# Layer norm pieces and one output sum in other slots, and a PSUM ring that runs on over step boundaries

## What was changed

The statistics of row tiles 1 and 3 move from slots 38 and 53 to 35 and 55, the normalisations of row tiles 1 and 3 from 44 and 58 to 43 and 60, and GpSimd's powers to slots 28, 37, 47 and 56, ahead of the mask of the same slot. The output sum that stood in slot 17 goes to slot 18. The `ps1` bank of an item is its number in the ring modulo 3: before, the number within the step; after, the number over all steps. 74 is not a multiple of 3, so before the change the first two items of a step used the banks that the last two but one and the last item of the step before had used, and waited for them.

```diff
-STATS_AT, RSTD_AT, NORM_AT = (26, 38, 46, 53), (27, 39, 47, 54), (30, 44, 50, 58)
+STATS_AT, RSTD_AT, NORM_AT = (26, 35, 46, 55), (28, 37, 47, 56), (30, 43, 50, 60)
...
-        last_turn_bank = RING.index(("c", 3, -1)) % 3
+        last_turn_bank = (B * len(RING) + RING.index(("c", 3, -1))) % 3
...
-        def bank1(item):
+        def bank1(k, item):
 
-            return ps1[:, RING.index(item) % 3, :]
+            return ps1[:, (k * len(RING) + RING.index(item)) % 3, :]
...
             def step(k, parity):
                 for u in range(SLOTS):
+                    if u in RSTD_AT: form_rstd(k + 1, RSTD_AT.index(u))
                     b, n = pass2(k, u)
                     if have(b) and on_gpsimd(b, n):
                         mask(b, n)
                     if u == 8 and k - 2 != LAST: add_bo(k - 2, 2)
                     if u == 12 and k - 2 != LAST: add_bo(k - 2, 3)
-                    if u in RSTD_AT: form_rstd(k + 1, RSTD_AT.index(u))
...
-                    if u % 4 == 1:
+                    if u % 4 == 1 and u != 17 or u == 18:
 
                         T = (u // 4 - 1) % 16
...
             def wait_bank1(k, item):
 
-                at = RING.index(item)
-                before = [(k, i) for i in reversed(range(at))] + [(k - 1, i) for i in reversed(range(at, len(RING)))]
-                for kb, i in before:
-                    if i % 3 != at % 3:
-                        continue
+                at = k * len(RING) + RING.index(item) - 3
+                while at >= 0:
+                    kb, i = divmod(at, len(RING))
+                    at -= 3
                     if RING[i][0] == "s":
```

More of the change, by code:

```diff
@@ L442, in step @@
                             act.wait_ge(ln_done, due(4 * b + g))
-                        item = bank1(("s", (u - 1) % SLOTS))
+                        item = bank1(k if u else k - 1, ("s", (u - 1) % SLOTS))
                         nc.scalar.activation(item, item, ACT.Exp, scale=-1.0,
@@ L493, in step @@
                                 act.wait_ge(qkv_done, due(12 * k))
-                            nc.scalar.activation(hT_hi[:, :, P * n:P * n + P], bank1((kind, n, rel)).rearrange("p (t q) -> p t q", q=P),
+                            nc.scalar.activation(hT_hi[:, :, P * n:P * n + P], bank1(k, (kind, n, rel)).rearrange("p (t q) -> p t q", q=P),
                                                  ACT.Relu).then_inc(h_hi_done, 1)
@@ L498, in step @@
                             act.wait_ge(m_turned, due(2 * b + n + 1))
-                            turned = bank1((kind, n, rel)).bitcast(BF16)
+                            turned = bank1(k, (kind, n, rel)).bitcast(BF16)
                             act.wait_ge(vector_masked, due(vector_before(64 * (b - 1) + 48 + 8 * n + 8)))
@@ L560, in take_turn @@
                     nc.vector.scalar_tensor_tensor(
-                        out=hT_lo[:, :, P * n:P * n + P], in0=bank1((kind, n, rel)).rearrange("p (t q) -> p t q", q=P), scalar=0.0,
+                        out=hT_lo[:, :, P * n:P * n + P], in0=bank1(k, (kind, n, rel)).rearrange("p (t q) -> p t q", q=P), scalar=0.0,
                         in1=hT_hi[:, :, P * n:P * n + P].bitcast(F32), op0=ALU.max, op1=ALU.subtract
@@ L566, in take_turn @@
                     dve.wait_ge(c_in, due(32 * (4 * b + n)))
-                    nc.vector.tensor_copy(c_rows[:], bank1((kind, n, rel))[0:32, 0:P]).then_inc(c_rows_done, 1)
+                    nc.vector.tensor_copy(c_rows[:], bank1(k, (kind, n, rel))[0:32, 0:P]).then_inc(c_rows_done, 1)
             def split_weight(n):
@@ L607, in step @@
                         dve.wait_ge(scores1, due(64 * b + n + 1))
-                        nc.vector.tensor_tensor_reduce(bank1(("s", u)), bank1(("s", u)), bias_q[:, qt, :], -SCALE, 3.0e38,
+                        nc.vector.tensor_tensor_reduce(bank1(k, ("s", u)), bank1(k, ("s", u)), bias_q[:, qt, :], -SCALE, 3.0e38,
                                                        ALU.add, ALU.min, neg_max[:, g % 2, col:col + 1]
@@ L766, in turn @@
                     return
-                bank = bank1((kind, n, rel))
+                bank = bank1(k, (kind, n, rel))
                 wait_bank1(k, (kind, n, rel))
@@ L821, in step @@
                         wait_bank1(k, ("s", u))
-                        nc.tensor.matmul(bank1(("s", u)), q_stack[0:STACK, g, j, P * qt:P * qt + P],
+                        nc.tensor.matmul(bank1(k, ("s", u)), q_stack[0:STACK, g, j, P * qt:P * qt + P],
                                          k_stack[0:STACK, g, j, :], start=True, stop=True).then_inc(scores1, 1)
```

## What the kernel has to compute

```python
h = jnp.maximum(_layernorm(x, axis=-1), 0.0)
q, k, v = (heads(h @ W + b) for W, b in ((Wq, bq), (Wk, bk), (Wv, bv)))
scores = jnp.einsum('bhqd,bhkd->bhqk', q, k) / math.sqrt(32)
scores = jnp.where(adj[:, None] == 0, -jnp.inf, scores)
out = jnp.einsum('bhqk,bhkd->bhqd', jax.nn.softmax(scores, axis=-1), v)
x = x + out.transpose(0, 2, 1, 3).reshape(b, s, 512) @ Wo + bo
```

## Baseline

| | |
|---|---|
| time, median of 3 runs | 1663.86 us (1663.39 to 1666.87) |
| the profiled execution's own time | 1666.74 us |
| its span | 1664.9 us |
| TensorE matmul busy | 1602.4 us, 96% |
| VectorE busy | 1440.1 us, 86% |
| ScalarE busy | 1457.6 us, 88% |
| GpSimd busy | 709.9 us, 43% |
| chain that ended last, by engine | PE 83%, DVE 6%, ACT 4%, issue 4% |

### Profiler output for the unedited kernel

The page is one execution under the profiler, slowest core; times in us unless marked ns, Lnnn a source line. Parts: engine busy times, 40 slices in busy tenths (PEclk is TensorE's granted clock), DMA queues, the critical chain, the costliest instruction groups (busy, mean ns, idle before and its releaser), DMA issues.

```text
span 1664.9 us, 27600 instructions
## 1 busy us (share of the span) xinstructions
PE 1602.4 (96%) x7745; PEld 1030.2 (62%) x7745; DVE 1440.1 (86%) x3504; ACT 1457.6 (88%) x3500; POOL 709.9 (43%) x641
## 2 busy tenths in 40 slices
PE   6799999999999999999999999999999999999987
PEld 4556666666666666666666666666666666666643
DVE  4889889888888989889898889989889898888885
ACT  3699899989999989899988998989898989999994
POOL 2044443543443544444453443544443443443442
PEclk9799999999999999999999999999999999999998
DMA  6434343433434344343433434344343434433320
GB/s 208 104 91 114 96 119 87 122 90 114 117 89 126 86 122 115 96 116 90 121 91 116 120 90 120 88 122 112 96 118 84 123 92 118 119 84 104 90 75 26
DMA packets 117168, 175.17 MB, mean 105 GB/s; under 512 B 30861, under 2 KB 32921, under 8 KB 117017
## 3 DMA queue, kind: packets, MB, share of 16 engines
q1 hardware_dynamic: 112536, 171.83, 37.8%
q10 hardware_dynamic: 4480, 1.58, 0.4%
HBM read 54.79 MB, written 16.78 MB: 43 GB/s over the span
## 4 chain that ended last, share of the span: by engine, by line
PE 83%; DVE 6%; ACT 4%; issue 4%; SPq 2%; DMA 1%; ACTq 0%; DVEq 0%
PE psP L758 37%; PE ps L822 16%; PE psO L852 13%; PE ps L834 13%; ACT ps L444 2%; DVE ps L608 2%; SPq L233 2%; PE ps L772 2%; DVE probs L622 1%; PE ps L778 1%; ACT bias_k L501 1%; ACT probs L484 1%; ACT keep_k L503 1%; DVE neg_max L608 0%; DMA q_stack<-part_hi 0%
## 5 line engine op out<-in xcount | busy, mean ns | idle before, releaser
L608 DVE CUSTOM_DVE_ANT_0 ps<-ps,bias_q 128x512 f32<-128x512 f32 x1024 | 708.6, 693 | 174.3 <-PE ps L822 167.1
L359 POOL TENSOR_TENSOR probs<-probs,keep_k 128x512 int32<-128x512 int32 x438 | 565.4, 1311 | 678.3 <-ACT probs L484 676.7
L444 ACT ACTIVATE ps<-ps,neg_max 128x512 f32<-128x512 f32 x1024 | 685.1, 669 | 115.2 <-DVE neg_max L608 92.9
L484 ACT ACTIVATE probs<-ps 128x512 f32<-128x512 f32 x1024 | 618.4, 604 | 16.8 <-PE ps L834 14.2
L822 PE MATMUL ps<-k_stack,q_stack 96*128 96x512 f32 x1024 | 453.2, 443 | 34.9 <-ACT ps L444 29.5
L834 PE MATMUL ps<-q_stack,k_stack 98*128 98x512 f32 x1024 | 411.5, 403 | 6.0 <-ACT probs L484 3.6
L622 DVE SCALAR_TENSOR_TENSOR probs<-bias_k,probs 128x512 f32<-128x512 bf16 x512 | 380.3, 743 | 3.4 <-ACT probs L484 3.2
L822 PEld LDWEIGHTS ps<-k_stack,q_stack 96*128 96x128 f32 x1024 | 193.2, 189 | 300.1 <-ACT ps L444 194.7
L852 PE MATMUL psO<-probs,v_sb 128*32 128x512 f32 x2048 | 275.4, 609 | 4.5 <-ACT probs L484 1.5
L834 PEld LDWEIGHTS ps<-q_stack,k_stack 98*128 98x128 f32 x1024 | 195.6, 191 | 45.3 <-ACT probs L484 17.4
L444 ACT ACTIVATION_READ_ACCUMULATOR ps<-ps,neg_max 128x1 f32 x1024 | 214.5, 210 | 0.0
(11 more groups left out here) (79 smaller groups left out, 1998.3 us busy)
## 6 DMA issues: line engine op xcount, KB each, us to landing
q_stack<-part_hi SPq DMA_DIRECT2D x512, 64.0 KB, 2.0
k_stack<-part_hi SPq DMA_DIRECT2D x504, 64.0 KB, 2.0
x_tile<-in_x_dram SPq DMA_DIRECT2D x66, 256.0 KB, 3.0
adj_tile<-in_adj_dram SPq DMA_DIRECT2D x64, 256.0 KB, 3.0
q_stack<-part_lo SPq DMA_DIRECT2D x256, 64.0 KB, 2.0
k_stack<-part_lo SPq DMA_DIRECT2D x256, 64.0 KB, 2.0
y_tile<-in_x_dram SPq DMA_DIRECT2D x62, 256.0 KB, 2.9
out_dram<-y_tile SPq DMA_DIRECT2D x62, 256.0 KB, 2.1
```

The costliest lines, as they stand in the source:

```text
L359: nc.gpsimd.tensor_tensor(bits, bits, keep_k[:, kt // 2, :], ALU.mult).then_inc(gpsimd_masked, 1)
L444: nc.scalar.activation(item, item, ACT.Exp, scale=-1.0, bias=neg_max[:, g % 2, col:col + 1], accum_out=exp_sum[:, col:col + 1]).then_inc(e ...
L484: nc.scalar.activation(probs[:, n % P_RING, :], ps2[:, n % 2, :], ACT.Exp, scale=SCALE).then_inc(exp2_done, 1)
L608: nc.vector.tensor_tensor_reduce(bank1(("s", u)), bank1(("s", u)), bias_q[:, qt, :], -SCALE, 3.0e38, ALU.add, ALU.min, neg_max[:, g % 2, c ...
```

## A guess before measuring

TensorE was taken to bound the kernel; removing a 0.65 us wait less 0.26 to 0.4 us of delay nets 0.25 to 0.4 us a step, 4 to 6 us over 16 steps, giving 1658.8 us, range 1652.5 to 1664.5 us.

## Measured

New time over old: 0.9956, so close to no change.

With the change the kernel takes 1656.39 us (median of 8 runs, 1653.37 to 1660.24), the kernel before 1664.9 us in the same comparison (median of 8 runs, 1659.15 to 1666.87). The ratio is 0.9956, with a 95% interval of 0.9942 to 0.9970: about 7.3 us less (0.0044 x 1664.9); the two medians lie 8.5 us apart. The profiled execution after took 1660.24 us, its span is 1658.4 us against 1664.9 us.

The account below looks back on a forecast made before the run.

Parts of the forecast that it names:

- Both terms of that sum: Per step: a saved TensorE wait of 0.65 us before slot 41, less 0.26 to 0.4 us of delay through slots 36 to 38.
- TensorE bounds the kernel: TensorE idled three times a step for first-pass exponentials, 1.2 us a step; only shortening one of these waits helps.
- The statistics in slot 38 make one of them: Statistics ahead of slot 39's maximum make TensorE late at slot 41: 0.49 us idle plus 0.17 us hidden, 0.65 us.
- In slot 35 it costs 0.26 to 0.4 us back: VectorE idles only 0.53 us there, so part of the piece's 0.93 us stays as delay, reaching slot 40's tile.
- Net 0.25 to 0.4 us a step: Gain left per step after the delay in the new place, 4 to 6 us over 16 steps.
- The ring brings margin only: At the step's start the awaited exponential ended 0.24 us early, so the old ring cost no wait.
- The statistics out of slot 53, the output sum and GpSimd's power weigh little: Statistics put in 55 can add some tenths before slot 59; the others free work TensorE didn't visibly wait for.
- The wait at slot 55: TensorE's wait near slot 55 hangs on ScalarE's copies of the turned mask, not on slot 53's statistics.
- The other side: Statistics in slots 35 and 55 each delay exponentials 0.5 us beyond the saving, every step: 1672 us; slower by over 0.2%: 0.07.

## Afterwards

### Why the prediction was right, and which terms were mis-sized

What made the kernel 0.44% faster (ratio 0.9956, 0.9942 to 0.9970) is one move: the layer norm statistics of row tile 1 (the second of four) left slot 38 for slot 35, and a wait of TensorE in each step went with it. With that move alone the kernel took 1653.86 us against 1663.13 us, ratio 0.9946 (0.9929 to 0.9963); with the rest of the change and this piece put back the ratio was 1.000 (0.9988 to 1.0012). The prediction, 1658.8 us with the gain at 4 to 6 us, named this piece and its mechanism, and its range of 1652.5 to 1664.5 us held the time. Its net gain a step, 0.25 to 0.4 us, was too small: the traces show 0.59 us. Both terms of that sum were off, the gain by 0.13 us and the price by 0.07 to 0.21 us.

- *TensorE bounds the kernel, and only a shorter one of its three waits per step can move the end.* Right for the gain: of 36 waits for first-pass exponentials in twelve steps 24 are left, and the span fell by 6.5 us with TensorE's busy time the same. VectorE's and ScalarE's work didn't shrink to match, 1438.9 and 1455.7 us against 1440.1 and 1457.6 us. The price of the move shows in no idle time of the matmuls, though: the tile of slot 40 came 0.19 us later, and only its weight load shows it, idle for 0.47 us where it was 0.28 us.
- *The statistics in slot 38 make one of them, worth 0.65 us a step.* Right in its mechanism, and mis-sized by 0.13 us. The piece delayed VectorE's maximum of slot 39, ScalarE's exponential of it and so the release of the PSUM bank that slot 41 needs. The interval between the score tiles of slots 40 and 41 fell from 2.18 to 1.51 us, by 0.67 us. Besides, the first matmul behind the wait was followed only after 0.34 us (in the kernel before at 841.77 and 842.11 us) and not 0.23 us; without the wait that is gone too, and the next interval fell from 1.51 to 1.40 us. Together 0.78 us. The rows of the kernel before, the maximum of slot 39 and the matmul behind the late tile:

```profile
840.14 0.70 DVE L608 CUSTOM_DVE_ANT_0 ps<-ps,bias_q 128x512 f32<-128x512 f32 x1
...
842.11 0.40 PE L834 MATMUL ps<-q_stack,k_stack 98*128 98x512 f32 x1
```

  The maximum started at 840.14 us, right behind the statistics and their aggregation, though its tile had been started at 837.96 us, 2.18 us earlier; in slot 42, where VectorE is free, a maximum starts 0.43 us behind its tile. So VectorE took its work in program order, and the piece in front held it back. In the words of the Trainium skill, Perfetto Trace Analysis, "Tensor Engine Instruction (MATMUL, LD_WEIGHTS)", "ACT/DVE/GPSIMD are strict FIFO"; this trace agrees for VectorE.
- *In slot 35 it costs 0.26 to 0.4 us back, at the tile of slot 40.* The place was right, the size was too large. It cost 0.19 us: the interval between the tiles of slots 39 and 40 went from 1.65 to 1.84 us in the whole change, and to 1.85 us with the one move alone. The upper end, 0.4 us, is the piece's 0.93 us less the 0.53 us that VectorE's row shows as idle. But the next instruction can start together with the 0.14 us in which the accumulator of a maximum is read, so the gap to fill was 0.67 us, from 833.37 to 834.04 us in the kernel before:

```profile
833.37 0.14 DVE L608 DVE_READ_ACCUMULATOR2_ANT neg_max<- 128x1 f32 x1
...
834.65 0.14 DVE L608 DVE_READ_ACCUMULATOR2_ANT neg_max<- 128x1 f32 x1
834.65 0.69 DVE L625 SCALAR_TENSOR_TENSOR probs<-keep_k,probs 128x512 f32<-128x512 int32 x1
```

  In the new place statistics and aggregation took 0.89 us (828.60 to 829.49), 0.22 us more than that gap.
- *Net 0.25 to 0.4 us a step, 4 to 6 us over 16 steps.* Too small: it was 0.78 - 0.19 = 0.59 us, over 15 to 16 steps 8.9 to 9.4 us. The move alone gave 9.0 us (by its interval 6.2 to 11.8 us), the whole change 7.3 us (5.0 to 9.7 us).
- *The ring brings margin only.* Right for the kernel before: the ring alone gave 1.0008 (0.9997 to 1.0019). What the prediction didn't see is that another piece of the change uses that margin up. The normalisation in slot 60 makes VectorE 0.22 us later at the boundary; with the old ring and the new slots the tile of slot 1 then waits, 0.08 us around the boundary in each step. That kernel took 1657.17 us, ratio 0.9965 (0.9950 to 0.9980), which its interval doesn't tell from the whole change. That it is the normalisation is read from the timeline (the maximum of slot 61 is the first to be late, 0.68 us behind its tile where it was 0.43 us), not from a run with it alone.
- *The statistics out of slot 53, the output sum and GpSimd's power weigh little.* Right taken together: with all of them in place and only row tile 1 back in slot 38 the ratio was 1.000. None was run alone. The wait at slot 55, which the prediction laid to ScalarE's copies of the turned mask, stayed in both kernels, 12 times at 0.33 us. The maximum of slot 18 did start 0.64 us earlier behind its tile (1.11 to 0.47 us), but no tile of TensorE had waited for it.
- *The other side, both new places costing 0.5 us more than is saved, 1672 us.* It didn't come. The slot 35 piece gave back only 0.19 us. VectorE's backlog after slot 55 is 0.5 us longer (the maximum of slot 56 starts 1.65, not 1.16 us behind its tile), but it is worked off before a tile waits.

What stays open: the whole change measured 7.3 us, the one move alone 9.0 us, in two separate comparisons. The two intervals overlap, so this may be no difference. The granted clock doesn't tell them apart: its mean over the runs was 0.9885 with the whole change and 0.9887 with the one move. Within one kernel the times do go with it: of 24 runs of the kernel before the fastest, 1657.35 us, had a granted clock of 0.993 and the slowest, 1667.01 us, one of 0.988. The traces point both ways. The step of 64 slots was 99.34 us with the whole change and 99.19 us with the one move alone, where the other pieces would cost 0.15 us; it was 99.91 us with only row tile 1 put back and 99.93 us in the kernel before, where they would cost nothing. What the three profiled kernels with the new slot 55 and slot 60 pieces have in common is one wait of 0.8 to 0.9 us of the output matmul in slot 58, once in sixteen steps; the whole change also has 0.05 us a step more behind slots 1 and 2.

### What to carry to other kernels

In a kernel bound by one engine with several small waits in each step, find for each wait the instruction that stood ahead of the one which released it, and move that; here the pieces that delayed only work with time to spare were worth nothing. A piece put into a gap costs about its length less the gap (here 0.89 - 0.67 = 0.22 us, of which 0.19 us reached TensorE), and behind an instruction that reads its accumulator the gap begins where that read starts, not where the row's idle time does. A buffer ring whose length doesn't divide the step's items has shorter distances at the boundary; look at the margin there after each move, since a move elsewhere can use it up.

### What the runs showed of the hardware

The wait at slot 41 cost TensorE more than its idle time: of the 0.78 us only 0.49 us was shown as idle. The rest was 0.17 us under the modelled end of the matmul before, and 0.11 us because the second matmul came 0.34 us and not 0.23 us behind the first. Why it did isn't shown.

The pieces other than row tile 1 lengthened some of VectorE's masks and shortened others, and the timeline points to what runs beside them on GpSimd. In the kernel before, GpSimd's power of slot 54 waited for VectorE's statistics of slot 53 and held back the sum queued behind it (L350) until 864.21 us. In the kernel after, GpSimd had no wait ahead of that sum. The mask of the same place before, then GpSimd's sum and the mask after:

```profile
859.39 0.69 DVE L625 SCALAR_TENSOR_TENSOR probs<-keep_k,probs 128x512 f32<-128x512 int32 x1
```

```profile
853.97 1.30 POOL L350 TENSOR_TENSOR y_tile<-y_tile,bo_row 128x512 f32<-128x512 f32 x1
...
854.16 1.66 DVE L625 SCALAR_TENSOR_TENSOR probs<-keep_k,probs 128x512 f32<-128x512 int32 x1
```

The mask, which took 0.69 us at the same place before, takes 1.66 us: it ends (855.82) some 0.55 us after GpSimd's sum (855.27). Of the 74 masks L625, 6 took over 1 us before and 20 after; of the 512 masks L622, 45 before and 19 after, and their mean on the page fell from 743 to 707 ns. With the statistics of row tile 1 moved alone the counts are 6 and 45, with everything else moved and these left in slot 38 they are 20 and 19, so it is the other pieces that change them; which of them does isn't shown. The maxima L608, which have only one input in SBUF, took at most 0.73 us, 1024 in either kernel. This fits the Trainium skill, SBUF — State Buffer, "Who interferes with whom": a VectorE instruction with two SBUF inputs contends with a GpSimd instruction that reads SBUF, and one with at most one SBUF input, outside the 2-port perf modes, does not.

None of it moved the time: the kernel with only row tile 1 put back in slot 38 has the new GpSimd order and a ratio of 1.000. The timeline shows the room that took it up. The maximum of slot 53, next behind the long mask, started 1.71 us behind its tile, not 0.76 us, but ScalarE was at its copies of the turned mask until then, and the exponential started 3.04 us behind the tile, against 3.05 us before.
